# Four column quarters for dt and skip, a new stage order in the loop, and merged sequences for the first and last turns

## The edit

dt and skip no longer accumulate over the four parts of the contraction. Each part multiplies into its own quarter of the output partitions (32 weight columns, 128 moving columns), ScalarE copies the four quarters to SBUF, and one more matmul with a constant matrix adds them up and turns them. `w_skip` is padded from 8 to 32 columns. The first tap of bc and `dt_raw` on VectorE wait for that last matmul. `ORDER` has another sequence for every engine; all engines now run 5 turns ahead of the loop instead of their own number, and more stages are late ones (`+`). The turns outside the loop run by `FIRST_TURNS` and `LAST_TURNS`, which merge the phases' stages in any order.

```diff
                     for k in range(KT):
-                        last = T.matmul(bank[6][:, 128:128 + 2 * H], statesT[:, k, :], w["in"][:, k, DPROJ - 2 * H:],
-                                        start=(k == 0), stop=(k == KT - 1))
+                        last = T.matmul(bank[6][32 * k:32 * k + 32, 384:512], w["in"][:, k, DPROJ - 32:], statesT[:, k, :],
+                                        start=True, stop=True)
                     last.then_inc(*hyd.give("bc_dt"))
+
+                def hyd_sum_dt(i):
+                    pe.wait_ge(*s["hyd_act"].at("conv_bc", i))
+                    pe.wait_ge(*s["dt_act"].at("dt_parts", i))
+                    T.matmul(bank[6][:, 128:128 + 2 * H], dt_parts[:], w["sum_dt"], start=True, stop=True).then_inc(*delta.give("dt_summed"))
...
                     for k in range(KT):
-                        last = T.matmul(bank[6][:, 320:320 + H], xs[:, k, :], w["skip"][:, k, :], start=(k == 0), stop=(k == KT - 1))
+                        last = T.matmul(bank[6][32 * k:32 * k + 32, 384:512], w["skip"][:, k, :], xs[:, k, :], start=True, stop=True)
                     last.then_inc(*hyd.give("cb_skip"))
+
+                def hyd_sum_skip(i):
+                    pe.wait_ge(*s["hyd_act"].at("skip_parts", i))
+                    T.matmul(bank[6][:, 320:320 + H], skip_parts[:], w["sum_skip"], start=True, stop=True).then_inc(*hyd.give("skip"))
...
+                def hyd_dt_parts(i):
+                    act.wait_ge(*s["hyd_pe"].at("bc_dt", i))
+                    if started(i - 1):
+                        act.wait_ge(*s["dt_pe"].at("dt_summed", i - 1))
+                    S.copy(dt_parts[:], bank[6][:, 384:512]).then_inc(*delta.give("dt_parts"))
+
+                def hyd_skip_parts(i):
+                    act.wait_ge(*s["hyd_pe"].at("cb_skip", i))
+                    if started(i - 1):
+                        act.wait_ge(*s["hyd_pe"].at("skip", i - 1))
+                    S.copy(skip_parts[:], bank[6][:, 384:512]).then_inc(*hyd.give("skip_parts"))
...
                 def hyd_bc1(i):
                     dve.wait_ge(*s["hyd_act"].at("conv_bc", i))
+                    dve.wait_ge(*s["dt_pe"].at("dt_summed", i))
+                    dve.nop(nofuse=True)
                     tap(bank[6], (KT,), "bc", 1, i)
...
     "tensor": """
-        hyd.out+ hyd.squares+ slc.pooled1+ hyd.token_rows+ slc.states+ hyd.add+ slc.statesT+ slc.sharesT0+
-        hyd.project_bc hyd.project_x0 slc.sharesT1+ hyd.project_x1 slc.sharesT2+ slc.sharesT3+ hyd.project_x2
-        slc.norm att.norm hyd.project_x3 slc.logits0 att.bilinear dt.turn gnn.norm slc.logits1 att.values0
-        att.values1 att.logits0 gate.project0 gnn.hidden0 slc.logits2 gnn.hidden1 hyd.cb att.logits1 slc.logits3
-        gate.project1 gnn.messages0 att.weights0 gate.project2 gate.project3 hyd.transpose slc.pooled0
-        att.weights1 gnn.messages1 hyd.y att.out""",
+        att.logits1+ gate.project1+ gate.project2+ gate.project3+ slc.pooled0+ att.weights0+ gnn.messages1+
+        att.weights1+ hyd.y+ att.out+ hyd.out+ hyd.squares+ slc.pooled1+ hyd.token_rows+ slc.states+ hyd.add+
+        slc.statesT+ slc.sharesT0+ gnn.norm hyd.project_bc slc.sharesT1+ hyd.project_x0 slc.sharesT2+ dt.sum
+        hyd.project_x1 att.norm slc.sharesT3+ slc.norm hyd.project_x2 hyd.project_x3 slc.logits0 att.bilinear
+        dt.turn slc.logits1 att.values0 gnn.hidden0 att.values1 att.logits0 slc.logits2 gate.project0
+        gnn.hidden1 hyd.cb slc.logits3 gnn.messages0 hyd.transpose hyd.skip""",
...
+LAST = max(LAG[phase] + late for table in ORDER.values() for phase, _, late in table)
...
+    advance(FIRST_TURNS[engine])
+    with eng.Fori(loop, NP) as k:
         run(engine, stages, k)
-    for k in range(NP, NP + last):
-        run(engine, stages, k)
+    for phase in LAG:
+        begun[phase] += (NP - loop) * len(of_pair[phase])
+    advance(LAST_TURNS[engine])
```

More of the change, by code:

```diff
@@ L46 @@
 CHUNKS = N // STEPS
-CONST_PARTS = {"ident": 128, "fold": 128, "starts": 65, "starts_rev": 65, "diag": 64}
+CONST_PARTS = {"ident": 128, "fold": 128, "starts": 65, "starts_rev": 65, "diag": 64, "sum_dt": 16, "sum_skip": 8}
 def constants():
@@ L64, in constants @@
         "diag": s == t[:, 0:64],
+        "sum_dt": p % 32 - 16 == t[:, 0:16],
+        "sum_skip": p % 32 == t[:, 0:8],
     }
@@ L105 @@
     "slc_pool": ["rstd"] + [f"shares{n}" for n in range(TP)],
-    "hyd_pe": ["bc_dt", "x", "cb_skip", "xT", "y", "out", "square_sum", "token_rows", "x_added"],
-    "hyd_act": ["conv_bc", "tanh_bc", "conv_x", "tanh_x", "cb", "xT", "squares", "out", "spread0", "spread1"],
+    "hyd_pe": ["bc_dt", "x", "cb_skip", "xT", "skip", "y", "out", "square_sum", "token_rows", "x_added"],
+    "hyd_act": ["conv_bc", "tanh_bc", "conv_x", "tanh_x", "cb", "skip_parts", "xT", "squares", "out", "spread0", "spread1"],
     "hyd_dve": ["bc_tap1", "bc_tap0", "silu_bc", "x_tap1", "x_tap0", "silu_x", "scan_bw", "skip", "scan_fw", "mix_fw", "mix",
@@ L113 @@
     "gate_dve": ["z_gate"],
-    "dt_pe": ["dt_turned"],
-    "dt_act": ["exp_dt", "decay"],
+    "dt_pe": ["dt_summed", "dt_turned"],
+    "dt_act": ["dt_parts", "exp_dt", "decay"],
     "dt_dve": ["dt_raw", "dt_neg", "dt_den", "dt_inv", "dt_s", "dt_s2"] + [f"series{k}" for k in range(SERIES)] + ["dt_log", "dt", "dt_a"],
@@ L142 @@
     "in_wT": (DI, DPROJ), "conv_w": (128, 3 * (KT + 1)), "conv_b": (128, KT + 1), "dt_bias": (1, H), "A_log": (1, H), "skip_D": (1, H),
-    "fcD_wT": (DI, H), "norm_w": (128, KT), "hy_out_wT": (DI, DI), "out_wT": (DI, F), "out_b": (1, F),
+    "fcD_wT": (DI, 32), "norm_w": (128, KT), "hy_out_wT": (DI, DI), "out_wT": (DI, F), "out_b": (1, F),
     "W": (F, F), "a_1": (F, 1), "a_2": (F, 1), "a_12T": (F, F), "W_1": (F, F), "W_2": (F, F),
@@ L151 @@
     "sync": """
-        gnn.stats att.stats dt.decay_out dt.decay_in att.add""",
+        dt.decay_out+ dt.decay_in+ gnn.stats att.add+ att.stats""",
     "tensor": """
-        hyd.out+ hyd.squares+ slc.pooled1+ hyd.token_rows+ slc.states+ hyd.add+ slc.statesT+ slc.sharesT0+
-        hyd.project_bc hyd.project_x0 slc.sharesT1+ hyd.project_x1 slc.sharesT2+ slc.sharesT3+ hyd.project_x2
-        slc.norm att.norm hyd.project_x3 slc.logits0 att.bilinear dt.turn gnn.norm slc.logits1 att.values0
-        att.values1 att.logits0 gate.project0 gnn.hidden0 slc.logits2 gnn.hidden1 hyd.cb att.logits1 slc.logits3
@@ L158 @@
-        gate.project1 gnn.messages0 att.weights0 gate.project2 gate.project3 hyd.transpose slc.pooled0
-        att.weights1 gnn.messages1 hyd.y att.out""",
-    "scalar": """
[L161 to L165, removed]
@@ L166 @@
-    "vector": """
[L167 to L175, removed]
+        att.logits1+ gate.project1+ gate.project2+ gate.project3+ slc.pooled0+ att.weights0+ gnn.messages1+
@@ new lines @@
+    "scalar": """
+        slc.logits3+ hyd.gated+ hyd.out+ slc.pooled0+ att.elu+ slc.pooled1+ hyd.spread0+ hyd.spread1+
+        gnn.adjacency slc.statesT+ slc.sharesT0+ dt.parts slc.sharesT1+ hyd.conv_bc slc.sharesT2+ dt.exp
+        att.norm slc.sharesT3+ hyd.activate_bc slc.norm hyd.conv_x dt.decay att.bilinear gnn.norm slc.logits0
+        att.values0 hyd.activate_x gnn.hidden0 att.values1 att.logits0 slc.logits1 gnn.hidden1 hyd.cb hyd.skip
+        slc.logits2 att.exp0 att.logits1 gate.z att.exp1 hyd.transpose att.weights0 att.weights1""",
@@ new lines @@
+    "vector": """
+        gnn.stats gnn.moments att.elu+ gnn.var att.add+ slc.norms+ slc.inverse_norms+ slc.states+ slc.stats
+        slc.moments slc.var gnn.rows hyd.add+ att.stats att.moments att.var slc.rows att.rows dt.raw dt.neg
+        att.mask dt.den hyd.tap_bc1 dt.inv dt.s dt.s2 dt.series0 hyd.tap_bc0 dt.series1 dt.series2 dt.series3
+        dt.series4 hyd.activate_bc dt.series5 dt.series6 dt.log dt.sum dt.a slc.max0 hyd.tap_x1 slc.minus_max0
+        slc.max1 hyd.tap_x0 slc.minus_max1 slc.sum0 hyd.activate_x slc.inverse0 att.leaky0 slc.max2 att.masked0
+        slc.minus_max2 slc.sum1 att.minus_max0 slc.inverse1 hyd.scan_bw hyd.skip gnn.degree0 hyd.scan_fw
+        gnn.inverse0 gnn.scale0 slc.max3 att.leaky1 gnn.mixed0 slc.minus_max3 att.masked1 att.minus_max1 gate.z
+        hyd.mix_fw hyd.mix slc.sum2 att.inverse slc.inverse2 hyd.gated slc.sum3 slc.inverse3 gnn.degree1 att.out
+        gnn.inverse1 gnn.scale1 gnn.mixed1 hyd.squares att.negative gnn.add""",
@@ L176 @@
     "gpsimd": """
-        slc.logits1+ hyd.diag+ hyd.mix_bw+ slc.logits2+ hyd.mix_diag+ slc.logits3+ hyd.square_halves+
-        hyd.square_sum+ slc.pooled0+ hyd.squares+ hyd.bias slc.stats gnn.stats att.stats dt.starts_bw
-        dt.starts_fw""",
+        dt.starts_bw+ hyd.bias+ dt.starts_fw+ slc.logits1+ slc.logits2+ hyd.diag+ hyd.mix_bw+ hyd.mix_diag+
+        slc.logits3+ hyd.square_halves+ hyd.square_sum+ slc.pooled0+ hyd.squares+ gnn.stats slc.stats att.stats""",
 }.items()}
 LAG = {"gnn": 0, "slc": 1, "hyd": 2, "dt": 2, "gate": 2, "att": 3}
```

(83 more changed lines are left out.)

## The computation

```python
x = x + _L0_gnn_ref(_layernorm(x), adj, ...)   # messages along adj, two projections, relu
x = x + _L0_ffn_ref(_layernorm(x), ...)        # 8 heads of slice attention, Hydra mixer on the 64 slices
x = x + _L1_gnn_ref(_layernorm(x), adj, ...)   # masked attention over 256 nodes
x = x + _L1_ffn_ref(_layernorm(x), ...)        # a recurrence over 256 time steps
```

```python
zxbcdt = u @ in_w.T
dt = zxbcdt[..., -2 * H:]                       # 16 columns, contraction over 512
...
y = y + x_og * jnp.repeat(x_og @ fcD_w.T + Dp, P, axis=-1)   # skip: 8 columns, contraction over 512
```

## Where the time went without the edit

| what | value |
|---|---|
| time, median of 3 runs | 1291.03 us (1290.84 to 1293.04) |
| the profiled execution's own time | 1290.61 us |
| its span | 1288.8 us |
| PE (TensorE) busy | 1099.9 us, 85% |
| DVE (VectorE) busy | 946.7 us, 73% |
| ACT (ScalarE) busy | 547.2 us, 42% |
| POOL (GpSimd) busy | 335.5 us, 26% |
| first load of the recurrence issued | 836.9 us after the start |

### One profiled run, no edit

How to read it: one execution, slowest core, us unless ns; L and a number is a source line. 1 busy time by engine, 2 the same in 40 slices (tenths; PEclk the granted TensorE clock), 3 DMA queues, 4 the chain that set the end, 5 groups by cost and what they waited for, 6 DMA issues and landing times. The chain is left out here.

```text
span 1288.8 us, 33809 instructions
## 1 busy us (share of the span) xinstructions
PE 1099.9 (85%) x10145; PEld 839.4 (65%) x10145; DVE 946.7 (73%) x3723; ACT 547.2 (42%) x1883; POOL 335.5 (26%) x348
## 2 busy tenths in 40 slices
PE   5488999999999999999999997478888888788785
PEld 2367778778877878877887776345555555555553
DVE  1377988898898899889889865256666666666665
ACT  0134554554454455445445443233333333333333
POOL 1124434433433443443343332000000000000000
PEclk9999999999999999999999998689999999999998
DMA  8201021011101102101110101000000000000000
GB/s 252 83 17 51 18 59 41 17 58 43 46 26 58 41 17 58 41 21 53 57 42 18 43 26 42 9 21 18 20 20 17 20 20 18 18 20 19 18 20 14
DMA packets 55878, 48.31 MB, mean 37 GB/s; under 512 B 6391, under 2 KB 50683, under 8 KB 55836
## 3 DMA queue, kind: packets, MB, share of 16 engines
q1 hardware_dynamic: 49940, 39.64, 10.7%
q10 hardware_dynamic: 5896, 8.15, 2.0%
HBM read 39.12 MB, written 8.65 MB: 37 GB/s over the span
## 5 line engine op out<-in xcount | busy, mean ns | idle before, releaser
L1786 PEld LDWEIGHTS bank<-h_parts,v_rec 128*128 128x128 bf16 x2304 | 75.1, 96 | 177.7 <-DVE h_parts L1661 177.6
L1786 PE MATMUL bank<-h_parts,v_rec 128*128 128x32 f16 x2304 | 100.1, 178 | 89.5 <-DVE h_parts L1661 89.3
L1770 PE MATMUL bank<-v_rec 128*128 128x384 bf16 x759 | 165.5, 327 | 0.0
L1358 PE MATMUL bank<-statesT,w_in 128*128 128x128 f32 x1152 | 153.2, 278 | 4.7 <-ACT statesT L988 4.7
L1358 PEld LDWEIGHTS bank<-statesT,w_in 128*128 128x128 f32 x1152 | 142.0, 193 | 16.9 <-issue 9.5
L1733 POOL TENSOR_TENSOR rstd<-var,root 128x1 f32<-128x1 f32 x64 | 34.6, 540 | 398.1 <-DVE var L1628 398.1
L1706 ACT ACTIVATE factor<-bank 128x32 f32<-128x32 f32 x256 | 51.1, 200 | 203.5 <-PE bank L1791 203.5
L1655 DVE TENSOR_TENSOR_SCAN cell<-factor,addend 128x64 f32<-128x64 f32 x256 | 74.8, 292 | 73.8 <-ACT addend L1708 61.2
L1191 POOL TENSOR_TENSOR shares<-expo,ssum 128x512 f32<-128x512 f32 x64 | 71.9, 1125 | 190.3 <-DVE ssum L704 190.3
L1661 DVE TENSOR_TENSOR h_parts<-o_gate,tanh_c 128x32 f16<-128x32 f32 x256 | 49.2, 192 | 76.1 <-ACT tanh_c L1712 76.1
L1762 PE MATMUL bank<-rowsT,u_rec 128*128 128x128 f32 x384 | 91.4, 322 | 0.4 <-ACT rowsT L1700 0.4
(11 more groups left out here) (229 smaller groups left out, 2576.9 us busy)
## 6 DMA issues: line engine op xcount, KB each, us to landing
dec<-decay_scratch SPq DMA_DIRECT2D x32, 261.0 KB, 3.9
adj_a<-in_adj SPq DMA_DIRECT2D x16, 512.0 KB, 3.7
adj_t<-in_adj SPq DMA_DIRECT2D x16, 512.0 KB, 4.4
x_scratch<-X SPq DMA_DIRECT2D x32, 128.0 KB, 1.9
x_in<-x_scratch SPq DMA_DIRECT2D x64, 64.0 KB, 1.8
out<-x_out SPq DMA_DIRECT2D x64, 64.0 KB
w_in<-in_in_wT ACTq DMA_DIRECT2D x1, 2336.0 KB, 14.0
w_out<-in_hy_out_wT ACTq DMA_DIRECT2D x1, 1024.0 KB, 11.8
```

The lines of the kernel that those rows point to most:

```text
L1358: last = T.matmul(psum[:, (j % KT) * 128:(j % KT + 1) * 128], w["in"][:, k, j * 128:(j + 1) * 128], statesT[:, k, :], start=(k == 0), stop ...
L1770: T.matmul(bank[6][:, C:4 * C], w["v"][:, 0, 0:F], w["v"][:, n, :], start=True, stop=True)
L1786: T.matmul(gates[q % 2][g][:, k * B:(k + 1) * B], w["v"][:, share, g * F:(g + 1) * F], h_parts[:, 0, :], start=False, stop=True, skip_grou ...
```

## Measured

The edit saved 2.6% of the run time.

The kernel takes 1258.44 us (median of 4 runs, 1256.95 to 1260.26) against 1291.41 us for the kernel before. The ratio is 0.9743, with a 95% interval of 0.9725 to 0.9761, so 33 us are gone.

What follows compares the result with a forecast made beforehand. The prediction took TensorE to bound the graphs, with the recurrence untouched. Its terms, 11 us for the quarters, 9 for the wait and 7 for the merged ends, sum to 27 us, giving 1264 us, range 1246 to 1287.

Steps and rivals of the forecast that it cites:

- the three terms: In the graphs: dt and skip in quarters 11 us, TensorE's wait for attention values 9 us, merged first and last turns 7 us.
- TensorE bounds the graphs: In the graphs' loop: TensorE is the limit, busy 541.03 of 560 us, against VectorE's 499.20.
- doesn't stop it: In a loop turn: VectorE's 40.8 us of work doesn't prevent the gain, since TensorE's turn only falls to about 44.
- dt and skip in column quarters save 0.7 us of TensorE per pair, 11 us in all: In dt and skip: overlapping quarters save about 0.35 us twice per pair, 11 us over 16 pairs; ScalarE's copies cost nothing.
- its way to be slower: Quarters don't overlap, costing 10 us, and VectorE's longer chain through summed dt adds 1 us per turn; about 1300 us, chance 0.09.
- quarters that don't overlap: In dt and skip: quarters sharing all rows run without overlap, about 1.3 us each instead of 1, costing 10 us.
- The wait of 1.15 us a turn for the attention values goes: Ahead of the first attention logits: a stage between values0 and values1 gives ScalarE time; up to 13 us, counted as 9.
- The merged ends give 7 us: In the first and last turns: merging by phase gives back 6 us in the last, perhaps as much in the first; counted 7.

## Afterwards

### Why the prediction was right in the sum and wrong in its terms

The prediction was 1264 us, and 1258.4 us were measured. The direction and the size hold, but two of the three terms have the wrong size and the wrong cause. That the sum came out close is luck.

The main cause of the 33 us is that a loop turn became 2.07 us shorter on VectorE. A turn is closed by VectorE's work from the norms of the slice states to the mix that y needs, and then 11.4 us of TensorE back to back. VectorE's part took 34.25 us before and takes 32.18 us after, and the turn fell from 45.82 to 43.75 us: 22.7 of the 33 us over the loop. Most of the rest are the merged ends. The part of the loop's gain that the runs isolate is one stage. In the kernel before, VectorE activated bc (two operations, which write bT and cT) right behind the last dt stages, side by side with GpSimd's operations that dt releases, and they took 1.06 us each instead of 0.28. The new order does them earlier. Moving this one stage back in the loop of the kernel after took 20.3 of the 33 us away again (1278.8 us). Moving it forward in the kernel before gave 11.8 us (1278.9 us) and a turn of 45.06 us. So what it is worth depends on the order around it. A further 1.2 us a turn, down to 43.83 us with the new order and the old dt and skip, came with the rest of the new order. VectorE's other shortened operations point the same way (the masked maximum went from a mean of 841 to 587 ns, the negated maximum from 639 to 162 ns, and both stayed slow where bc alone was moved), but no run isolated them.

- *"TensorE bounds the graphs", and VectorE's 40.8 us per turn "doesn't stop it".* This step failed. TensorE's busy share was 97% in the loop, but a turn was closed through VectorE: in all eight kernels that were run, the turn is 11.6 us longer than VectorE's stretch from the norms to the mix. With bc back behind dt that stretch was 1.89 us longer and the turn 1.88 us, while dt and skip in quarters, 0.68 us less on TensorE, made the turn 0.08 us shorter.
- *dt and skip in column quarters save 0.7 us of TensorE per pair, 11 us in all.* The duration was right: 0.68 us. The 11 us were not. With the new order and the old dt and skip the kernel took 1261.6 us, so that the quarters are worth 3.2 us by the medians, within the noise of the two. Put into the old order, they made the kernel 7 us slower (1298.2 against 1290.8 us), because the copy and the sum, which the prediction counted as costing nothing or only TensorE's time, stand ahead of VectorE's dt chain, which then waits 0.36 us a turn. The prediction had named this longer chain as half of its way to be slower; the other half, quarters that don't overlap, didn't come.
- *The wait of 1.15 us a turn for the attention values goes, since the new order puts a stage between them, 9 us.* The wait did go, but not for that reason, and it wasn't the loss itself. In the new order, with a stage between the values, it was back at 1.1 us a turn as soon as bc was activated behind dt. With 0.89 us of other work put between the values in the old order, the turn fell by only 0.24 us, and the kernel by 5.9 us (1286.2 against 1292.2 us). With TensorE's sequence left alone and bc moved on VectorE, the wait fell to 0.4 us and the turn by 0.76 us. TensorE waited for ScalarE, and ScalarE stood in its fixed order behind an exponential that waited 1.49 us for VectorE. The quarters and this wait were counted as 20 us, of which the loop's share is some 17; the loop gave 11 x 2.07 = 22.7 us.
- *The merged ends give 7 us.* This term held: without the merging the kernel takes 1266.9 us, 8.4 us more. The split was off: it saves 6.1 us in the first turns, which the prediction hadn't looked at, and 3.2 us in the last.

The missed terms nearly cancelled: some 8 us too much for the quarters stood against VectorE's shorter instructions, which the prediction didn't count at all. The trace of the kernel before showed them, had durations been compared with size: 1.06 us for 64x128 elements (L817) beside 0.69 us for 128x512 (L825) with the same kind of operation.

### What to carry to other kernels

Where engines run fixed sequences and meet only at semaphores, a busy share of 97% on one engine doesn't by itself make it the bound: look for the chain that spans the turn, and ask what a microsecond less on the busy engine would wait for next. Before reordering, list instructions that take longer than their size explains and look at what GpSimd does in the same stretch; moving one such VectorE stage away from GpSimd's was worth 12 to 20 us here, and 40% less time for two groups of matmuls 3.2 us by the medians, which is within their noise. A wait on the busiest engine can be a symptom: filling 0.9 us of it with other work gave 0.24 us of the turn, and making the late input come earlier gave 0.76 us.

### What the runs showed of the hardware

A VectorE operation with two SBUF inputs took longer beside GpSimd's work, and by no fixed factor: what it lost follows what was left of GpSimd's operation. bT took 0.28 us alone, 1.06 us beside a `seed` operation of 1.05 us, and cT 1.27 us beside one on X of 1.32 us; each ended about 0.15 us behind GpSimd's. A scan that takes 1.24 us otherwise and started 0.67 us ahead of the end of a GpSimd operation took 1.77 us. An operation that reads PSUM kept its time beside the same GpSimd work (the maximum over the logits, 0.69 us). GpSimd is held up as well: in the kernel after its multiplication into `shares` takes 1.04 us alone, and took 1.90 us where it started behind VectorE's scan of 1.23 us:

```profile
446.34 1.23 DVE L907 TENSOR_TENSOR_SCAN seed<-dec,seed 128x520 f32<-128x520 f32 x1
...
442.94 1.04 POOL L1268 TENSOR_TENSOR shares<-expo,ssum 128x512 f32<-128x512 f32 x1 [2.75 <-DVE ssum L767]
446.50 1.90 POOL L1268 TENSOR_TENSOR shares<-expo,ssum 128x512 f32<-128x512 f32 x1 [2.53 <-DVE ssum L767]
```

The Trainium skill states this in "SBUF — State Buffer", section "SBUF: two separate sides", as a lock that goes to whichever starts first and blocks the other; the scan isn't slowed there (1.23 us), and GpSimd is, which agrees.

Four float32 matmuls of 32 weight columns and 128 moving columns that share all rows overlapped: the four took 0.43 us together (L1458), against 1.16 us for four of 128 weight columns and 128 moving columns (L1435, both in the timeline of the kernel after).
